# Self-attention with its projections, weighing and border transposes in smaller parts, its bias tables loaded in four parts each and its q and k weights loaded later

**Trace summary.** The page is one execution under the profiler, slowest core; times in us unless marked ns, Lnnn a source line. Parts: engine busy times, 40 slices in busy tenths (PEclk is TensorE's granted clock), DMA queues, the critical chain, the costliest instruction groups (busy, mean ns, idle before and its releaser), DMA issues. The chain is left out here.

```text
span 4607.6 us, 89417 instructions
## 1 busy us (share of the span) xinstructions
PE 3910.4 (85%) x36730; PEld 2369.2 (51%) x36730; DVE 2465.7 (54%) x4665; ACT 1573.2 (34%) x3005; POOL 902.6 (20%) x1012
## 2 busy tenths in 40 slices
PE   6999897889998878799988787999887837999992
PEld 3666444546664445466644454666444523444441
DVE  3666335766664357666643576767335763222224
ACT  2444125744441257344412573444125710000000
POOL 2333100113331001133310011333100101222220
PEclk8999899999999999999999999999999978999996
DMA  7332258633322586332225863322258613544545
GB/s 245 102 88 83 83 194 305 202 102 102 90 82 83 198 303 202 104 102 86 82 83 205 299 203 107 95 86 81 83 205 301 205 67 91 125 114 125 127 116 167
DMA packets 257093, 659.34 MB, mean 143 GB/s; under 512 B 20752, under 2 KB 70080, under 8 KB 253456
## 3 DMA queue, kind: packets, MB, share of 16 engines
q1 hardware_dynamic: 241264, 616.06, 40.2%
q0 software_dynamic: 15120, 35.46, 4.0%
q10 hardware_dynamic: 320, 2.23, 0.1%
HBM read 384.84 MB, written 210.11 MB: 129 GB/s over the span
## 5 line engine op out<-in xcount | busy, mean ns | idle before, releaser
L481 ACT ACTIVATE sc<-sc,nmax 128x1024 f32<-128x1024 f32 x512 | 587.3, 1147 | 904.0 <-DVE nmax L679 903.2
L445 POOL TENSOR_SCALAR sc<-sc,pinv 128x1024 f32<-128x1024 f32 x512 | 572.5, 1118 | 1357.3 <-DVE pinv L687 1340.5
L951 PE MATMUL psum<-pts,wct 32*64 32x256 f32 x8192 | 470.3, 380 | 69.8 <-PEq L946 64.5
L679 DVE CUSTOM_DVE_ANT_0 sc<-psum,table_a 128x1024 f32<-128x1024 f32 x256 | 313.2, 1224 | 346.7 <-PE psum L935 252.4
L951 PE MATMUL psum<-xall,wct 32*64 32x256 f32 x8192 | 473.4, 380 | 19.2 <-issue 19.1
L785 DVE CUSTOM_DVE_ANT_0 sc<-psum,big 128x896 f32<-128x896 f32 (+7 forms) x512 | 373.3, 748 | 216.2 <-PE psum L1113 177.7
L925 PE MATMUL psum<-xt,w_all 128*128 128x256 f32 x1792 | 419.2, 387 | 15.0 <-PEq L920 15.0
L481 ACT ACTIVATE sc<-sc,xmax 128x896 f32<-128x896 f32 (+7 forms) x512 | 394.5, 772 | 70.1 <-DVE xmax L785 64.7
L951 PEld LDWEIGHTS psum<-pts,wct 32*64 32x64 f32 x8192 | 331.5, 133 | 157.3 <-issue 121.3
L925 PEld LDWEIGHTS psum<-xt,w_all 128*128 128x128 f32 x1792 | 333.0, 191 | 141.1 <-issue 99.9
L455 POOL TENSOR_SCALAR_AFFINE_SELECT big<-big 128x256 f32<-128x256 f32 (+1 forms) x192 | 92.6, 482 | 1325.2 <-DMA big<-skew_d 1325.1
(11 more groups left out here) (160 smaller groups left out, 5634.1 us busy)
## 6 DMA issues: line engine op xcount, KB each, us to landing
wct<-xall SPq DMA_DIRECT2D x576, 128.0 KB, 2.4
big<-skew_d SPq DMA_DIRECT2D x48, 1024.0 KB, 5.2
w_sb<-w_dram SPq DMA_DIRECT2D x48, 1024.0 KB, 5.4
big<-skew_d SPq DMA_DIRECT2D x48, 768.0 KB, 4.4
table_a<-rows_d SPq DMA_DIRECT2D x33, 960.0 KB, 5.6
table_b<-rows_d SPq DMA_DIRECT2D x33, 960.0 KB, 7.7
big<-skew_d SPq DMA_DIRECT2D x32, 896.0 KB, 4.6
big<-skew_d SPq DMA_DIRECT2D x32, 640.0 KB, 4.7
```

The source lines that it names most:

```text
L445: pool.tensor_scalar(sc[k % 4][:, :], sc[k % 4][:, :], pinv[:, k % 4:k % 4 + 1], 1.0, ALU.mult, ALU.mult).then_inc(probs_scaled, 1)
L481: act.activation(tile, tile, ACT.Exp, bias=least, scale=-1.0, accum_out=total).then_inc(probs_ready, 1)
L679: dve.tensor_tensor_reduce(sc[k % 4][:, :], SLOT[h], table[h][:, off:off + S], -1.0, BIG, ALU.add, ALU.min, nmax[:, k % 4:k % 4 + 1]).then ...
L951: mm = pe.matmul(OSUM[HEAD[h], a, :], v_all[rows, ST * (b % GROUPS) + b // GROUPS, HEAD[h]], ptf[h][rows, QG * b:QG * b + QG], start=(b == ...
```

**Old kernel.**

| | before |
|---|---|
| time, median of 3 | 4609.83 us |
| profiled execution, its own time | 4609.45 us |
| its span in the profile | 4607.6 us |
| TensorE (PE) busy | 3910.4 us, 85% |
| VectorE (DVE) busy | 2465.7 us, 54% |
| ScalarE (ACT) busy | 1573.2 us, 34% |
| GpSimd (POOL) busy | 902.6 us, 20% |
| granted TensorE clock, mean | 0.952 of 2.4 GHz |

**Task.**

```python
q = (x @ wq).reshape(B, S, N_HEADS, D_KV)      # 16 heads of 64
k = (x @ wk).reshape(B, S, N_HEADS, D_KV)
v = (x @ wv).reshape(B, S, N_HEADS, D_KV)
scores = jnp.einsum('bqhd,bkhd->bhqk', q, k)
bias = rel_emb[buckets]                        # of key position - query position
scores = scores + jnp.transpose(bias, (2, 0, 1))[None]
weights = softmax(scores, axis=-1)
context = jnp.einsum('bhqk,bkhd->bqhd', weights, v).reshape(B, S, N_HEADS * D_KV)
return context @ wo
```

**Patch.** The projections come in 12 parts where they came in 6: v in four of 256 tokens, the next pair's k and then q in four of 256 tokens each, in four PSUM buffers where there were two. They are spread over tiles 2 to 7 as 3, 3 and 2 blocks of v, then 1, 2, 2 and 3 parts of k and q. The next pair's tile 0 scores wait for nine copied parts where they waited for all. `weigh` has three parts, of 16, 8 and 8 key blocks, and VectorE transposes tiles 0 and 1 of the next pair in pieces as these parts set `ptf` free. From tile 3 on the first transpose of the tile before is issued ahead of the bias additions. Each bias table is loaded in four parts, released after tiles 3, 6 and 7. The next q and k weights are asked for once the output of the pair before was copied.

```diff
-PARTS = 6
+PARTS = 12
+WEIGHED = (0, 16, 24, 32)
+TABLE_PARTS = {3: [(S + 3 * P, TOEP)], 6: [(S, S + 3 * P)], 7: [(S - P, S), (0, S - P)]}
...
-        SPARE = [psum[:, 4:6, 2 * P:4 * P], psum[:, 6:8, 2 * P:4 * P]]
+        SPARE = [psum[:, 4 + i, 2 * P:4 * P] for i in range(4)]
...
-            def load_table(hp, i):
+            def load_table(hp, i, tiles=tuple(TABLE_PARTS)):
 
                 base = rows_d[2 * hp + i].rearrange("p n -> (p n)")
                 skewed = base[P - 1:P - 1 + P * (LINE - 1)].rearrange("(p n) -> p n", n=LINE - 1)
-                sp.dma_start(table[i][:, :], skewed[:, 0:TOEP]).then_inc(table_loaded[i], 16)
+                for t in tiles:
+                    for lo, hi in TABLE_PARTS[t]:
+                        loaded = table_loaded[i] if lo else table_rest_loaded[i]
+                        sp.dma_start(table[i][:, lo:hi], skewed[:, lo:hi]).then_inc(loaded, 16)
...
-                next_wqk(1)
-                sp.wait_ge(rows_stored[1], 16 * (HEADS - 2))
-                for hp in range(PAIRS - 1):
-                    spread_v()
-                    load_wv(hp + 1)
-                    if hp + 2 < PAIRS:
-                        next_wqk(hp + 2)
+                def next_table(hp, t):
+
                     for i in range(2):
                         sp.wait_ge(table_free[i], 1)
                         sp.sem_inc(table_free[i], -1)
-                        load_table(hp + 1, i)
+                        load_table(hp, i, (t,))
+
+                for hp in range(PAIRS - 1):
+                    next_wqk(hp + 1)
+                    if hp == 0:
+                        sp.wait_ge(rows_stored[1], 16 * (HEADS - 2))
+                    next_table(hp + 1, 3)
+                    spread_v()
+                    load_wv(hp + 1)
+                    next_table(hp + 1, 6)
+                    next_table(hp + 1, 7)
...
-                        if t == ST - 1:
+                        if t in TABLE_PARTS:
...
+                    more = hp < PAIRS - 1
+
+                    def copy_v(m):
+
+                        copy_part(m, vt[:, 2 * m:2 * m + 2, :].rearrange("p m d -> p (m d)"))
+
+                    def copy_qk(i):
+
+                        if more:
+                            buf = (kf, qf)[i // 4][1 - hp % 2]
+                            copy_part(4 + i, buf[:, QG * (i % 4):QG * (i % 4) + QG])
 
                     exponentials(0)
                     exponentials(1)
                     if hp > 0:
                         store_o(hp - 1)
-                    for n in range(2):
-                        exponentials(2 + n)
-                        copy_part(n, vt[:, 4 * n:4 * n + 4, :].rearrange("p (a m) d -> p a (m d)", a=2))
-                    for t in range(4, ST):
-                        exponentials(t)
-                        if hp < PAIRS - 1:
-                            copy_part(t - 2, half((qf, kf)[(t - 4) // 2][1 - hp % 2], t % 2))
+                    exponentials(2)
+                    copy_v(0)
+                    exponentials(3)
+                    copy_v(1)
+                    copy_v(2)
+                    exponentials(4)
+                    copy_v(3)
+                    copy_qk(0)
+                    exponentials(5)
+                    copy_qk(1)
+                    copy_qk(2)
+                    exponentials(6)
+                    copy_qk(3)
+                    copy_qk(4)
+                    exponentials(7)
+                    for i in range(5, 8):
+                        copy_qk(i)
                     act.sem_inc(max_ready, -TP)
-                    act.sem_inc(part_projected, -(PARTS if hp < PAIRS - 1 else 2))
+                    act.sem_inc(part_projected, -(PARTS if more else 4))
...
-                        dve.wait_ge(table_loaded[h], 16)
-                        dve.sem_inc(table_loaded[h], -16)
+                        dve.wait_ge(table_loaded[h], 48)
+                        dve.sem_inc(table_loaded[h], -48)
+                    if t == 1:
+                        dve.wait_ge(table_rest_loaded[h], 16)
+                        dve.sem_inc(table_rest_loaded[h], -16)
...
-                def turn(t, h):
+                def turn(t, h, first=0, last=KB):
 
                     k = 2 * t + h
                     tile = sc[k % 4][:, :].rearrange("p (b i) -> p b i", b=KB)
                     dve.wait_ge(probs_scaled, k + 1)
-                    if t == 0:
-                        for n in range(2):
-                            dve.wait_ge(half_weighed, n + 1)
-                            ins = dve.transpose(probs_t(h, t, KB // 2 * n, KB // 2 * n + KB // 2),
-                                                tile[:, KB // 2 * n:KB // 2 * n + KB // 2, :])
-                    else:
-                        ins = dve.transpose(probs_t(h, t, 0, KB), tile)
-                    ins.then_inc(probs_turned, 1)
+                    if t < 2:
+                        dve.wait_ge(part_weighed, WEIGHED.index(last))
+                    ins = dve.transpose(probs_t(h, t, first, last), tile[:, first:last, :])
+                    if last == KB:
+                        ins.then_inc(probs_turned, 1)
...
                     add_bias(0, 1)
                     invert_sum(0, 0)
+                    invert_sum(0, 1)
+                    turn(0, 0, 0, WEIGHED[1])
+                    turn(0, 1, 0, WEIGHED[1])
                     add_bias(1, 0)
-                    invert_sum(0, 1)
                     add_bias(1, 1)
                     invert_sum(1, 0)
                     invert_sum(1, 1)
-                    turn(0, 0)
-                    turn(0, 1)
+                    turn(0, 0, WEIGHED[1], WEIGHED[2])
+                    turn(0, 1, WEIGHED[1], WEIGHED[2])
+                    turn(1, 0, 0, WEIGHED[2])
+                    turn(1, 1, 0, WEIGHED[2])
+                    for t in range(2):
+                        for h in range(2):
+                            turn(t, h, WEIGHED[2], KB)
                     for t in range(2, ST):
+                        if t > 2:
+                            turn(t - 1, 0)
                         for h in range(2):
                             dve.wait_ge(probs_turned, 2 * (t - 2) + h + 1)
                             add_bias(t, h)
                         invert_sum(t, 0)
-                        turn(t - 1, 0)
+                        if t > 2:
+                            turn(t - 1, 1)
                         invert_sum(t, 1)
-                        turn(t - 1, 1)
                     turn(ST - 1, 0)
...
-                def project_v(n):
-
-                    if n == 0:
+                def project_v(m):
+
+                    if m == 0:
                         pe.wait_ge(wv_loaded, 16)
                         pe.sem_inc(wv_loaded, -16)
-                    for m in range(4):
-                        tok = P * (4 * n + m)
-                        for c in range(DC):
-                            mm = pe.matmul(SPARE[n][:, m // 2, P * (m % 2):P * (m % 2) + P], xt[:, c, tok:tok + P],
-                                           w_sb[:, 2, c, :], start=(c == 0), stop=(c == DC - 1))
-                    mm.then_inc(part_projected, 1)
-
-                def project_half(a, n):
-
-                    if (a, n) == (0, 0):
+                    for c in range(DC):
+                        mm = pe.matmul(SPARE[m // 2][:, P * (m % 2):P * (m % 2) + P], xt[:, c, P * m:P * m + P],
+                                       w_sb[:, 2, c, :], start=(c == 0), stop=(c == DC - 1))
+                    if m % 2 == 1:
+                        mm.then_inc(part_projected, 1)
+
+                def project_next_part(i):
+
+                    a, m = 1 - i // 4, i % 4
+                    if i == 0:
                         pe.wait_ge(wqk_loaded, 16)
                         pe.sem_inc(wqk_loaded, -16)
-                    pe.wait_ge(part_taken, 2 * a + n + 1)
-                    for m in range(2):
-                        col = HALF * n + 2 * P * m
-                        for c in range(DC):
-                            mm = pe.matmul(SPARE[n][:, m, :], w_sb[:, a, c, :], xt[:, c, col:col + 2 * P],
-                                           start=(c == 0), stop=(c == DC - 1))
+                    pe.wait_ge(part_taken, i + 1)
+                    for c in range(DC):
+                        mm = pe.matmul(SPARE[m], w_sb[:, a, c, :], xt[:, c, QG * m:QG * m + QG],
...
-                def weigh(half):
-
-                    if half == 0:
+                def weigh(part):
+
+                    if part == 0:
                         pe.wait_ge(v_spread, 16 * GROUPS * GROUPS)
                         pe.sem_inc(v_spread, -16 * GROUPS * GROUPS)
                         pe.wait_ge(probs_turned, TP)
                         pe.sem_inc(probs_turned, -TP)
-                    for b in range(KB // 2 * half, KB // 2 * half + KB // 2):
+                    for b in range(WEIGHED[part], WEIGHED[part + 1]):
                         for h in range(2):
```

(106 more changed lines are left out.)

**Effect.** Change in run time: -2.1%.

The changed kernel takes 4513.1 us (4 runs, 4509.74 to 4518.23) against 4612.51 us before, a ratio of 0.9785 with a 95% interval of 0.9771 to 0.9799. That is 99 us less, where 46 to 62 were forecast.

What follows compares the result with a forecast made beforehand. TensorE was taken as the limit in self-attention, idling at borders of pairs. 62 us of border waits saved, against 16 us of possible delay, gave 46 to 62 us less: 4556 us predicted, between 4525 and 4592 us.

Steps and rivals of the forecast that it cites:

- The two border waits: Self-attention, borders of pairs: waits for last copied projection and turned probabilities go, 15.5 us a sequence, 62 us in four.
- The cost at tiles 2 to 4: At tile 3: shorter v cycles meet VectorE/ScalarE chain, early transpose can delay some 0.5 us; 16 us over 32 pairs.
- should land in time: Loads: bias table parts and the later spread of v were expected to arrive in time; no size was given.
- The way to a slower kernel: v's later spread, queued with table parts, holds weighing 3 us in 32 pairs: 96 us more, about 4650; slower 0.07.

**Why the prediction was right in direction and too small.**

**Main cause.** The kernel became 99 us faster, from 4612.5 to 4513.1 us (ratio 0.9785, 0.9771 to 0.9799), for two causes at the border of two pairs of heads, where TensorE makes the next pair's tile 0 scores, weighs v with the turned probabilities and makes tile 1's scores in between. TensorE no longer waits there for the last copied projection and the last transposes: these waits fell from 93.1 to 28.2 us in the trace. And its weighing no longer runs dry of instructions beneath a burst of loads. With the new place of the loads alone, and the old order of work, the kernel took 4570.0 us (0.9911, 0.9895 to 0.9928), 38 us less than the runs of before beside it; the new order of work on top of it gave 57 (the medians of before differ by 4.6 us between the two sets of runs). The new order of work was not run without the new loads, and which of its parts gave how much was not tried.

**The two border waits: right.** The prediction took 15.5 us a sequence, 62 us in four, from the wait for the last copied projection (28.6 us over the span) and from that for the transposes but for the last pair. The first went to zero and the second from 64.5 to 28.2 us, one wait of about 7 us in each of the four last pairs: 65 us. Three parts of k and q after tile 7 took 5.45 us, and the last transpose ended 0.5 us before weighing began.

**The cost at tiles 2 to 4: too large.** It set 16 us against the gain, for VectorE's and ScalarE's chain at shorter cycles. In a pair of the first sequence the cycles of tiles 2, 3 and 4 came to 4.79, 5.00 and 5.63 us, with a single wait of 0.14 us for a slot. The waits for ScalarE's release of a slot rose from 64.2 to 68.7 us over the span, 4.5 us. So this step was right in kind and three to four times too large.

**The term that was missing: the step that failed.** The sum counted only waits on semaphores. It put the loads down as "should land in time", worth nothing, and looked at them only as loads that could be late. Their new place was worth 38 us: 65 less 4.5 and 38 more is 98.5 us, against 99 measured. In the kernel before, SyncE held the q and k weights until the last projection was copied, and the two tables, already free, stood in its queue behind them. So 2.5 MB went out at once, at 400 GB/s and more, just as weighing began. The 28 first halves of weighing took 38.1 us more than at the 7.16 us that each takes after the change. Of this, 24.3 us stood in the trace as "issue" waits, in 23 pieces; in the first sequence, where the prediction read its waits, it was 6.6 us, the next row of that view. Most of the rest was hidden in busy time: the matmuls of weighing count 943.7 us before and 928.1 us with the loads alone moved, 15.6 us less for the same work.

**What shows it.** A 1.92 MB copy from DRAM to DRAM that nothing waits for, put at the start of weighing in the changed kernel, cost 50 us (4563.3 us) and brought back 32.3 us of issue waits. The matmuls beneath it went on at 88 every 2 us, as without it, and TensorE ran dry as it ended. The first instruction packet of weighing began 1.6 to 2.8 us later than without the copy, 2.3 us on average, and TensorE's gap ended 2.1 to 2.5 us after that packet began, in all 28 borders. The same copy at tile 2, where TensorE takes in some 30 matmuls in 5 us, cost nothing (4514.4 us). The trace does not name the engine that a packet is for, but counts do: the queue of the late packet moved 294 packets of 16.4 KB in the kernel before, and TensorE ran 73,460 matmuls and weight loads there, 250 to a packet, where VectorE, ScalarE and GpSimd together ran 8,682 instructions. The Trainium skill, "Advanced Engine Details and Errata", section "ISA Cache", gives cache lines of 16 KB, 256 instructions. The trace agrees, with 250 to a packet.

Why the packet was as late as that is argued and not shown. The 23 packets of loads beside it took about 0.30 us each (85.8% of 16 engines in half a microsecond), so 2.3 us is the time of some eight of them on one engine, and eight is what each of 16 engines has of the 128 rows of one copy: an estimate that fits an engine finishing its share of a copy first. The Trainium skill, "DMA: Bandwidth & Descriptors", section "Queues, rings and completion order", has each DMA engine take turns between its queues, a whole packet at a time, with instruction refill in row 14 on the same 16 engines as data. No run here shows the turns. As to the row the trace differs: TensorE's refill is on queue 8 (294 packets, 4.82 MB, before), and queue 14 has 95 instruction packets, 0.78 MB.

**What the loads owe to what.** With the weights moved alone, the kernel before took 4575.0 us (0.9927, 0.9911 to 0.9944), a gain that cannot be told from that of all the loads moved. With the tables whole again, the changed kernel took 4517.9 us (0.9796, 0.978 to 0.9812), no loss that can be told from none. So the weights' place in the queue did it, and the four parts of the tables did nothing that these runs can measure. The kernel before shows the same in its own trace: at the border ahead of a sequence's last pair no q and k weights are asked for, the tables went out 3.63 us after tile 7's scores began, where elsewhere it was 7.1 to 7.6 us, and weighing had no issue wait there in any of the four sequences.

**The way to a slower kernel** that the prediction named, weighing held by a late spread of v, did not come: no wait of weighing is left but that of the last pairs.

**What to carry to other kernels.**

Look at what a queue holds back, and not only at when its load is needed: a load that waits for a late release delays all that stands behind it, and they then go out together. Where TensorE runs many short matmuls, keep large transfers away from that stretch, and read "issue" waits there, with the DMA share beside them, as a cost that can be had back. Waits on semaphores are not the whole idle time. Compare repetitions of the same work: the longest and the shortest border of the first sequence took 12.82 and 10.42 us, and the shortest was the one without the weights' load, which pointed at the missing term before the change was made.

**What the runs showed of the hardware.**

Data transfers slow TensorE's supply of instructions though no instruction waits for the data. With some 400 GB/s running, a stretch of 88 matmuls each 2 us ran dry for 1.2 us on average (32.3 us in 28 times, with the added copy; 1.8 us the longest). The gap comes at the end of the burst: before, PE was busy 0.80 of the 2 us from 176 to 178 us, when the DMA share had already fallen to zero. The matmuls beneath the burst were not slowed until then: 88 each 2 us at 415 GB/s, as without it. The same 1.92 MB beside some 30 matmuls in 5 us cost nothing (4514.4 us against 4513.1 without it). An overlap of 1 us at the start of weighing, with the whole tables in the changed kernel, cost next to nothing either. How long an overlap it takes was not tried.
